# Decoder layer on eight cores: residual, roots, value projection, row terms and expert weighting rebuilt, cross products contracted over 125 and 128 rows, new sequence

**Trace summary.** How to read it: one execution, slowest core, us unless ns; L and a number is a source line. 1 busy time by engine, 2 the same in 40 slices (tenths; PEclk the granted TensorE clock), 3 DMA queues, 4 the chain that set the end, 5 groups by cost and what they waited for, 6 DMA issues and landing times.

```text
span 173.5 us, 3454 instructions; the slowest of 8 cores (169.6 to 173.5 us)
## 1 busy us (share of the span) xinstructions
PE 156.2 (90%) x1185; PEld 102.8 (59%) x1188; DVE 120.5 (69%) x323; ACT 110.9 (64%) x268; POOL 63.0 (36%) x122
## 2 busy tenths in 40 slices
PE   7887968966997989999979999999999989999993
PEld 2465747845764956566636555876545665354772
DVE  1857989837758589999777986977867441658500
ACT  4176998285095258899758878646697883736220
POOL 8101498765957695866410333500001000000000
PEclk9999995696597599999999999999999999999999
DMA  3999954462400114522522622401002000000000
GB/s 51 268 308 290 315 197 109 96 136 47 131 5 4 41 54 134 136 67 45 157 56 61 151 87 60 129 7 60 2 4 79 15 30 6 2 0 0 0 30 30
DMA packets 9980, 14.77 MB, mean 85 GB/s; under 512 B 1787, under 2 KB 8331, under 8 KB 9291
## 3 DMA queue, kind: packets, MB, share of 16 engines
q1 hardware_dynamic: 9963, 14.55, 30.2%
HBM read 11.49 MB, written 2.88 MB: 83 GB/s over the span
## 4 chain that ended last, share of the span: by engine, by line
PE 65%; ACT 10%; DMA 9%; DVE 8%; issue 4%; SPq 3%; ACTq 0%; DVEq 0%
PE L L706 8%; PE O L630 7%; PE T L616 7%; PE S L590 6%; PE L L686 6%; DMA x_tiles<-in_x 5%; PE L L507 4%; PE L L519 3%; DVE mx L1424 3%; PE L L676 3%; DMA o_scratch<-o_sb 2%; PE S L676 2%; PE T L686 2%; PE L L696 2%; ACT pT L877 2%
## 5 line engine op out<-in xcount | busy, mean ns | idle before, releaser
L1424 DVE TENSOR_REDUCE mx<-S 128x2 f32<-128x512 f32 x64 | 41.0, 684 | 8.8 <-PE S L590 8.5
L917 ACT ACTIVATE pr<-T 128x512 f32<-128x512 f32 x64 | 35.5, 596 | 9.1 <-PE T L616 7.8
L590 PE MATMUL S<-ks,qs 72*128 72x256 bf16 x128 | 23.4, 285 | 1.8 <-DVE mx L1424 1.7
L616 PE MATMUL T<-qs,ks 75*128 75x256 bf16 x128 | 22.0, 273 | 2.3 <-DMA qs<-mT 1.4
L590 PEld LDWEIGHTS S<-ks,qs 72*128 72x128 bf16 x128 | 11.1, 101 | 10.4 <-DVE mx L1424 5.7
L616 PEld LDWEIGHTS T<-qs,ks 75*128 75x128 bf16 x128 | 10.9, 98 | 9.6 <-ACT pr L917 3.0
L630 PE MATMUL O<-pr,vaug 128*32 128x256 f32 x256 | 15.7, 382 | 0.0
L706 PE MATMUL L<-w,e 128*128 128x256 f32 x64 | 14.9, 381 | 0.2 <-ACT e L977 0.2
L706 PEld LDWEIGHTS L<-w,e 128*128 128x128 f32 x64 | 11.7, 190 | 1.9 <-ACT e L977 0.5
L686 PE MATMUL L<-w,xnT 128*128 128x512 f32 x24 | 11.2, 597 | 0.4 <-ACT s_sb L961 0.4
L479 PE MATMUL S<-y_out 128*128 128x512 bf16 x29 | 10.1, 475 | 1.5 <-POOL y_out L1056 1.3
(11 more groups left out here) (217 smaller groups left out, 316.2 us busy)
## 6 DMA issues: line engine op xcount, KB each, us to landing
w<-in_w SPq DMA_DIRECT2D x3, 1024.0 KB, 14.4
ks<-k_parts SPq DMA_DIRECT2D x12, 192.0 KB
qs<-q_parts SPq DMA_DIRECT2D x8, 288.0 KB
k_parts<-c_part SPq DMA_DIRECT2D x12, 64.0 KB, 2.9
q_parts<-q_part SPq DMA_DIRECT2D x12, 64.0 KB, 2.0
o_scratch<-o_sb SPq DMA_DIRECT2D x6, 128.0 KB, 1.8
num_den<-o_scratch SPq DMA_DIRECT2D x12, 64.0 KB
x_tiles<-in_x SPq DMA_DIRECT2D x4, 128.0 KB, 7.4
```

The source lines that it names most:

```text
L590: last = nc.tensor.matmul(s_bank[h % 2][:, qc * D:(qc + 1) * D], qs[0:MAX_ROW, b % RING, HEADS[h], qc * P:(qc + 1) * P], ks[0:MAX_ROW, b % ...
L616: last = nc.tensor.matmul(t_bank[h % 2][:, lc * D:(lc + 1) * D], ks[0:LAST_ROW, b % RING, HEADS[h], lc * P:(lc + 1) * P], qs[0:LAST_ROW, b ...
L917: nc.scalar.activation(pr[:, h // 4, h % 4, :, :].rearrange("p l q -> p (l q)"), t_bank[h % 2][:], ACT.Exp, scale=SCALE_X).then_inc(exp_do ...
L1424: nc.vector.tensor_reduce(mx[:, b, 2 * HEADS[h]:2 * HEADS[h] + 2], s_bank[h % 2][:].rearrange("p (c l) -> p c l", c=2), AX_X, ALU.max).the ...
```

**Starting point.**

| what | value |
|---|---|
| time, median of 3 runs | 175.56 us (174.94 to 175.9) |
| profiled execution, its own time | 175.42 us |
| span of its slowest core | 173.5 us (cores 169.6 to 173.5) |
| TensorE busy | 156.2 us, 90% |
| VectorE busy | 120.5 us, 69% |
| ScalarE busy | 110.9 us, 64% |
| GpSimd busy | 63.0 us, 36% |
| granted TensorE clock, mean of core 0 | 0.941 |
| moved by DMA | 14.77 MB |

**Reference program.**

```
x = x + attn(layernorm(x))      # 16 heads of 16, S = 64; weights Wq, Wk, Wv, Wo, biases
    scores = q k^T / 4
    scores += -sig(truth)*0.01*|k| + sig(balance)*0.1*entropy(softmax(scores))/log S
              + sig(order)*0.05*position + sig(justice)*0.1*(mean - scores)
              - sig(harmony)*0.1*mean|neighbour differences|
    attn = softmax(scores) v Wo^T + bo
x = x + gamma * xattn(layernorm(x), ctx, ctx)   # axes 64 x 256 per sequence, 8 heads:
    softmax over 256 of (8-row q)^T (8-row k) / sqrt(8), times v
x = x + experts(layernorm(x))   # router 256 -> 8, top two, softmax of the two logits,
    sum of weight * (silu(x w1) * (x w2)) w3    # 8 experts, 256 -> 128 -> 256
layernorm(x) = (x - mean) / sqrt(var + 1e-5)
```

**Patch.**

- **Residual 1:** the product with the identity that added x on TensorE goes; VectorE adds x to the projection out of PSUM in place of ScalarE's copy, and the statistics read the sum.
- **Roots:** ScalarE's logarithm takes 4 (var + eps) through scale and bias, and the Newton step has one instruction less after the root.
- **Value projection:** hT holds each token once (one copy, not two); even and odd heads go to the two halves of the output's lanes by 64-column tiles of half as many output columns; ScalarE copies them to vblk with 2 instructions, not 4. Wv's columns are ordered to match.
- **Row terms:** those that need no entropy are summed earlier on GpSimd, the rest on VectorE.
- **Expert weighting:** for tiles 0 to 2 GpSimd weighs the gate by a broadcast product, and VectorE multiplies 512 columns at once.
- **Cross products:** rows 72 to 124 of ks and qs hold zeros, loaded once for each of six ring places; the maximum's rows are 125 to 127.
- **Loads:** the identity and the small constants are issued by ScalarE's queue.
- **Sequence:** every slot in START is new (for example project_v of PE from 17, 28, 47, 103 to 22, 27, 49, 91); keep_clock has 32 slots as before; the calls of the new functions are added to the slot loops.

```diff
-    MAX_ROW = ROWS
-    LAST_ROW = ROWS + PARTS
+    LAST_ROW = P
+    MAX_ROW = P - PARTS
...
-            sp.dma_start(smalls[:], t["smalls"]).then_inc(small_in, 16)
-            sp.dma_start(ident[:], t["ident"]).then_inc(ident_in, 16)
...
+            def load_zeros(r):
+
+                sp.wait_ge(zeros_ready, 1)
+                for tile in (ks, qs):
+                    sp.dma_start(tile[ROWS:MAX_ROW, r, :, :].rearrange("p (n h) c -> p n (h c)", n=2),
+                                 zeros[ROWS:MAX_ROW, :].unsqueeze(1).to_broadcast([MAX_ROW - ROWS, 2, 2 * 2 * D])).then_inc(pads_in[r], 16)
...
-                        last = nc.tensor.matmul(b2[:, b * D:(b + 1) * D], hT[:, kc, b, :, :], wvo[:, 0, kc, :],
-                                                start=kc == 0, stop=kc == KC - 1)
+                        for par in range(2):
+                            last = nc.tensor.matmul(b2[64 * par:64 * par + 64, b * P:(b + 1) * P], hT[:, kc, 64 * b:64 * b + 64],
+                                                    wvo[:, 0, kc, par * P:(par + 1) * P], start=kc == 0, stop=kc == KC - 1)
                 last.then_inc(v_done, 1)
...
                 pe.wait_ge(kn_read, u + 1)
                 for n in range(8):
                     for b in range(2):
-                        last = nc.tensor.matmul(A_BANKS[u][2][64 * b:64 * b + 64, n * 34:(n + 1) * 34],
+                        col = 34 * (4 * (n % 2) + n // 2)
+                        last = nc.tensor.matmul(A_BANKS[u][2][64 * b:64 * b + 64, col:col + 34],
                                                 pT[:, n, 64 * b:64 * b + 64], vblk[:, u % 2, b, n, :, :],
...
-                                            start=kc == 0, stop=False)
-
-            def add_x(u):
-                pe.wait_ge(xb_ready, u + 1)
-                nc.tensor.matmul(A_BANKS[u][2][:, 0:D], ident[:], x[:, u, :], start=False, stop=True).then_inc(y_done, 1)
+                                            start=kc == 0, stop=kc == KC - 1)
+                last.then_inc(y_done, 1)
 
             def cross_scores(b, h):
                 v = HX * b + h
                 if h == 0:
+                    if b < RING:
+                        pe.wait_ge(pads_in[b], 32)
...
+            act.dma_start(ident[:], t["ident"]).then_inc(ident_in, 16)
+            act.dma_start(smalls[:], t["smalls"]).then_inc(small_in, 16)
...
-            def rsqrt(v, ready, u, done):
+            def rsqrt(v, var, ready, u, done):
                 act.wait_ge(ready, u + 1)
-                link(nc.scalar.activation(v[:, 1:2], v[:, 0:1], ACT.Ln))
+                link(nc.scalar.activation(v[:, 1:2], var, ACT.Ln, scale=4.0, bias=smalls[:, EPS4:EPS4 + 1]))
                 nc.scalar.activation(v[:, 2:3], v[:, 1:2], ACT.Exp, scale=-0.5).then_inc(done, 1)
...
-            def residual1(u):
-                act.wait_ge(var2_ready, u + 1)
-                nc.scalar.activation(x1[:, u, :], A_BANKS[u][2][:, 0:D], ACT.Copy).then_inc(x1_ready, 1)
...
-                for i in range(2):
-                    ins = nc.scalar.activation(hT[:, :, :, i, :],
-                                               A_BANKS[u][0][:, 0:D].rearrange("p (c b t) -> p c b t", c=2, b=2), ACT.Copy)
-                ins.then_inc(hT_ready, 1)
...
                 for par in range(2):
-                    for b in range(2):
-                        rr = slice(64 * par, 64 * par + 64)
-                        ov = vblk[rr, u % 2, b, :, par, 0:16].rearrange("p (j m) e -> p m j e", m=2)
-                        iv = A_BANKS[u][2][rr, b * D:(b + 1) * D].rearrange("p (m j r e) -> p m j r e", m=2, j=4, r=2)[:, :, :, par]
-                        ins = nc.scalar.activation(ov, iv, ACT.Copy)
+                    rr = slice(64 * par, 64 * par + 64)
+                    ins = nc.scalar.activation(vblk[rr, u % 2, :, :, par, 0:16],
+                                               A_BANKS[u][2][rr, 0:D].rearrange("p (b n e) -> p b n e", b=2, n=8), ACT.Copy)
...
-            def row_terms(u):
+            def early_terms(u):
 
                 R = rows[:, u]
                 if u >= 1:
-                    pool.wait_ge(w_arg, u)
-                pool.wait_ge(rz_ready, u + 1)
-                pool.wait_ge(sed_done, u + 1)
+                    pool.wait_ge(early_ready, u)
+                pool.wait_ge(max_ready, 2 * u + 2)
                 pool.wait_ge(abs_done, u + 1)
                 pool.wait_ge(sum_done, u + 1)
                 pool.wait_ge(logs_ready, u + 1)
-                link(tt(R[:, ENT, :], R[:, RZ, :], R[:, SED, :], ALU.mult))
-                link(tt(R[:, ENT, :], R[:, LNZ, :], R[:, ENT, :], ALU.subtract))
                 link(tt(R[:, T0:T0 + 5, :], R[:, 0:5, :], cf[:], ALU.mult))
                 link(tt(R[:, T0:T2, :], R[:, T0:T2, :], R[:, T2:T4, :], ALU.add))
-                link(tt(R[:, T0, :], R[:, T0, :], R[:, T1, :], ALU.add))
-                link(tt(R[:, T1, :], R[:, T4, :], R[:, T0, :], ALU.add))
+                tt(R[:, T0, :], R[:, T0, :], R[:, T1, :], ALU.add).then_inc(early_ready, 1)
+
+            def late_terms(u):
+
+                R = rows[:, u]
+                pool.wait_ge(rz_ready, u + 1)
+                pool.wait_ge(sed_done, u + 1)
+                link(tt(R[:, SED, :], R[:, RZ, :], R[:, SED, :], ALU.mult))
+                link(tt(R[:, SED, :], R[:, SED, :], cf[:, 3, :], ALU.mult))
+                pool.wait_ge(early_ready, u + 1)
+                link(tt(R[:, T0, :], R[:, T0, :], R[:, SED, :], ALU.subtract))
+                link(tt(R[:, T1, :], R[:, T0, :], R[:, T4, :], ALU.add))
                 link(tt(R[:, T0, :], R[:, T0, :], R[:, T1, :], ALU.subtract))
                 tt(R[:, T4, :], R[:, T0, :], R[:, T4, :], ALU.add).then_inc(w_arg, 1)
...
+            def weigh(k, i):
+
+                pool.wait_ge(wt_ready, k + 1)
+                pool.wait_ge(sg_ready, 2 * k + i + 1)
+                half = sg[:, i * HALF:(i + 1) * HALF].rearrange("p (e f) -> p e f", e=4)
+                tt(half, half, wt[:, k % 2, 4 * i:4 * i + 4].unsqueeze(2).to_broadcast([P, 4, P]), ALU.mult).then_inc(sgw_ready, 1)
...
-            def layernorm_stats(v, st8, src, done):
+            def layernorm_stats(st8, src, done):
                 link(nc.vector.bn_stats(st8[:, 0:6], src))
-                link(nc.vector.bn_aggr(st8[:, 6:8], st8[:, 0:6]))
-                nc.vector.tensor_scalar(v[:, 0:1], st8[:, 7:8], EPS, None, ALU.add).then_inc(done, 1)
-
-            def newton(v, ready, var_ready, u, done=None):
-
+                nc.vector.bn_aggr(st8[:, 6:8], st8[:, 0:6]).then_inc(done, 1)
+
+            def newton(v, var, ready, var_ready, u, done=None):
+
+                dve.wait_ge(var_ready, u + 1)
+                link(nc.vector.tensor_scalar(v[:, 0:1], var, EPS, -4.0, ALU.add, ALU.mult))
                 dve.wait_ge(ready, u + 1)
-                dve.wait_ge(var_ready, u + 1)
                 link(nc.vector.scalar_tensor_tensor(out=v[:, 3:4], in0=v[:, 2:3], scalar=v[:, 2:3], in1=v[:, 0:1],
                                                     op0=ALU.mult, op1=ALU.mult))
-                link(nc.vector.tensor_scalar(v[:, 3:4], v[:, 3:4], -0.5, 1.5, ALU.mult, ALU.add))
-                ins = nc.vector.tensor_tensor(v[:, 3:4], v[:, 3:4], v[:, 2:3], ALU.mult)
+                ins = nc.vector.scalar_tensor_tensor(out=v[:, 3:4], in0=v[:, 3:4], scalar=3.0, in1=v[:, 2:3],
+                                                     op0=ALU.add, op1=ALU.mult)
...
+            def late_terms(u):
 
                 R = rows[:, u]
-                if u >= 1:
-                    dve.wait_ge(w_arg, u)
                 dve.wait_ge(rz_ready, u + 1)
                 dve.wait_ge(sed_done, u + 1)
-                dve.wait_ge(abs_done, u + 1)
-                dve.wait_ge(sum_done, u + 1)
-                dve.wait_ge(logs_ready, u + 1)
-                link(nc.vector.tensor_tensor(R[:, ENT, :], R[:, RZ, :], R[:, SED, :], ALU.mult))
-                link(nc.vector.tensor_tensor(R[:, ENT, :], R[:, LNZ, :], R[:, ENT, :], ALU.subtract))
-                link(nc.vector.tensor_tensor(R[:, T0:T0 + 5, :], R[:, 0:5, :], cf[:], ALU.mult))
-                link(nc.vector.tensor_tensor(R[:, T0:T2, :], R[:, T0:T2, :], R[:, T2:T4, :], ALU.add))
...
-                link(nc.vector.tensor_tensor(recw[:, 0, :], o[:, :, 16], rows[:, u, W, :], ALU.mult))
+                weight = rows[:, u, W, :].rearrange("p (j m r) -> p m j r", j=4, m=2)
+                den, inv = (recw[:, i, :].rearrange("p (m j r) -> p m j r", j=4, m=2) for i in range(2))
+                link(nc.vector.tensor_tensor(den, o[:, :, 16].rearrange("p (m j r) -> p m j r", j=4, m=2), weight, ALU.mult))
                 link(nc.vector.reciprocal(recw[:, 1, :], recw[:, 0, :]))
-                link(nc.vector.tensor_tensor(recw[:, 1, :], recw[:, 1, :], rows[:, u, W, :], ALU.mult))
-                for m in range(2):
-                    om = o.rearrange("p (j m r) e -> p m j r e", j=4, m=2)[:, m, :, :, 0:16]
```

(258 more changed lines are left out.)

21 lines of the change are left out of this document (4 added, 17 removed), and 32 rows, old and new, of the table START.

**After the run.** Run time went up by 53.2%.

The changed kernel takes 269.29 us (median of 10 runs, 268.37 to 270.96) beside 176.78 us of the kernel before, measured alongside; the ratio is 1.5315, 95% interval 1.5254 to 1.5377. The forecast was 171.0 us.

A forecast was written before the change was run, and what follows sets the result against it. Latency was taken to bound the kernel up to 60 us, TensorE's work from 100 to 120 us. Gains of 2.8 + 1.0 + 1.0 + 0.3 less 0.6 make 4.5 us, so 171.0 us, range 167.5 to 174.5.

The forecast's parts named there:

- The term for the padding: Zero rows of ks and qs: 2.6 MB more, about 9 us of DMA time, with 0.6 us allowed against the gain.
- The case that I named for slower: Padding transfers hold up weights, context and first query parts; cross products start 5 us later, giving 177 us; slower had chance 0.09.
- The value projection in pairs of 64-column tiles: Value projection on TensorE: narrow tiles overlap, a tile's 1.92 us falls by 0.96 at full clock; 2.8 us counted of 4.7.
- Contracting more rows costs no streaming time: Cross products: padding takes no streaming time, as a pair of 256-column products takes 0.22 us with 72 and 75 rows.
- All other terms together: The gains apart from the padding: 2.8, 1.0, 1.0 and 0.3 us.
- the identity product: TensorE's product that adds x goes, 0.43 us four times, 1.7 us; 1.0 counted, as VectorE's sum replaces a ScalarE copy.
- fewer copies: Halving the copies of hT and vblk on ScalarE's early chain gives 1.0 us, an estimate.
- row terms and weighting: Row terms and expert weighting mostly hide; 0.3 us gained.

**Why the prediction was wrong.**

**The main cause.** The padding of rows 72 to 124 is written by twelve transfers of 53 rows each, and a transfer of 53 rows runs at the rate of one of the 16 DMA engines: 217 KB in 8.6 us, 25 GB/s at a DMA share of 0.07, against 298 GB/s at a share of 0.98 in the busiest stretch of the kernel before. Ten of them are issued ahead of the first query parts on the same queue, so the first cross product starts at 129.3 us instead of 51.1. With each transfer cut into 48 and 5 rows, and everything else of the change kept, the kernel took 178.6 us instead of 269.29. With the padding alone put into the kernel before, it took 272.34 us (one run). The Trainium skill, "DMA: Bandwidth & Descriptors", section "Why a DMA increments its semaphore by 16 and not by 1", says that a transfer is spread over the largest number of engines up to 16 that divides the size of the slowest dimension on both sides. By that rule 53 gives 1 engine, 48 gives 16, 36 gives 12, and 17 gives 1. The runs agree as far as they show it: 53 and 17 rows moved at 20 to 28 GB/s, 36 rows in bursts of up to 210 GB/s, and the form with 36 + 17 rows took 204.17 us (one run), between 178.6 and 269.29 in about the proportion of the rows left at the low rate. The counts of 12 and 16 engines are not read from a trace.

**The step that failed.** The term for the padding failed. I priced it by its bytes at the rate of other transfers (2.6 MB at 298 GB/s, 9 us of DMA time), took the DMA share of 0.28 from 40 to 50 us for room, and allowed 0.6 us. The rate of 298 GB/s belonged mostly to loads of weights and context to 128 rows. At 8.6 us each the twelve take 103 us, and the padding added 91 us to the kernel over its form with 48 + 5 rows. The case that I named for slower, parts held up behind the padding and a late start of the cross products, was the right mechanism, but it was put at 5 us late without a sum for it, and at a chance of 0.09; the start was 78 us late. A mean DMA share says how busy the 16 engines are together, and here it said nothing of a transfer that uses one of them or of the queue behind it: at a share of 0.07 the queue was held for 8.6 us at a time.

**Where the time went.** The slowest cores of the two profiled executions span 268.0 and 173.5 us, 94.5 us apart. Of these, 78.2 us are the later start of the cross products (129.3 against 51.1 us). A second stall of 14.84 us stands at 137 us, before the first product of the second sequence. Its query parts were issued at 130.5 us, right behind the last two padding transfers (128.1 and 128.8 us), and that issue itself held the queue for 9.19 us. The profile names no releaser for this stall, so its cause is inferred from this order. The rest, about 1.5 us, is not broken down. The lower mean clock of the changed kernel (0.78 against 0.94 on these cores) is a consequence: it was 0.50 of full, 1.2 GHz, in the stretches where TensorE stood still (40 to 60 and 80 to 120 us), and 1.00 again from 180 us on. The kernel with 48 + 5 rows contracts the same 125 and 128 rows with a mean clock of 0.93 to 0.97 on its cores.

**What held.** The value projection in pairs of 64-column tiles overlaps as forecast: one tile takes 1.02 us at full clock (in the kernel with 48 + 5 rows) instead of 1.92, with 0.96 forecast. Contracting more rows costs no streaming time, as forecast: the median record is 273 ns with 72, 125 and 128 rows. The line that I cited for this shows 75 rows only (L616); the one for 72 rows (L590) stands next to others of it in the same chain, and with 125 and 128 rows a pair takes as long (last two lines, the kernel with 48 + 5 rows):

```profile
67.67 0.22 PE T L616 x2
67.89 0.22 PE S L590 x2
...
91.16 0.22 PE S L605 x2
...
91.60 0.22 PE T L631 x2
```

**What was mis-sized.** All other terms together (value projection, the identity product, fewer copies, row terms and weighting) were put at 5.1 us; the change without its padding measured 0.9841 of the kernel before, 2.8 us. The median span of each die's cores says the same, 3 us (170.6 and 171.1 us before, 167.9 and 167.7 after). The terms were added as if each lay on the path. On the eight cores the median of TensorE's busy time fell only from 152.1 to 151.0 us. Core 0, which I had read, was the slowest, with the low clock of 0.66 from 40 to 50 us; three of the other cores had 1.00 there. Which of the terms lost how much was not separated. The padding, well spread, costs about 4 us (178.6 us with it; 174.04 and 175.4 us without it on the same chip, 174.1 us on another) rather than 0.6. With it the first cross product starts at 50.8 to 54.7 us on the eight cores, and without it at 45.4 to 47.9 us. On core 0 from 30 to 40 us TensorE was busy 3.62 us with it and 6.91 us without, with the DMA share at 0.87 and 0.42, so there was less room for it that early than I took from 40 to 50 us of the kernel before. So the whole change with the padding cut well comes out about as fast as the kernel before or 1 to 2 us slower, not 4.5 us faster: an estimate from 4 - 2.8 us and from the median spans of the two dies, 172.8 and 172.7 us against 170.6 and 171.1. The two were not timed against each other closely enough for a ratio.

**To carry to other kernels.**

Before a transfer is priced by its bytes, look at its outermost count, here the rows, on both of its sides. Cut it so that nearly all of it has a count that is a multiple of 16 (48 + 5 rows instead of 53 took 91 us off here). The transfers of 53 rows also held up their queue, so it may pay to issue setup transfers that nothing needs yet behind those on the path, or on another queue; no run here tried either. A DMA share near 1/16 with a constant rate, while the other engines are idle, was here the mark of one DMA engine at work.

**What the runs showed of the hardware.**

- Transfers of 53 rows from SBUF to SBUF, in packets of 2 KB, moved 24 GB/s at a DMA share of 0.07 from 80 to 100 us. Transfers of 17 rows moved 20 to 28 GB/s. Cut into 48 + 5 rows the same bytes no longer held up the queue.
- The issue of a transfer is held when the queue has such transfers ahead: mostly 8.5 to 9.2 us for one issue, once 12.5, also for transfers of other shapes (L408, L419), against 0.4 to 0.8 us else.
- Zero rows added to a bfloat16 product (72 to 125, 75 to 128) left its median record at 273 ns, and gave no higher clock that these runs could show.
